# Delta rows: norm roots computed on GpSimd, the mask loaded earlier, output and key products placed anew on TensorE

## The diff under test

- From the fifth row on the two roots of a row are powers (exponents 0.5 and -0.5) on GpSimd, issued among the steps of the block inversion; ScalarE's Sqrt and VectorE's copy and reciprocal of them are left to the first four rows. The key's squares get a buffer of their own.
- ScalarE scales the first half of the previous output after the values' Silu and no longer at the start of the step, and squares the keys and queries in two halves.
- The mask `behind` is loaded at the start of the stage.
- The first turn of the output (four transposes) goes from ahead of the first wave to behind the second wave's key products. The whole output projection follows the attention; before, two of its eight heads came ahead of it.
- The 16 key and query products are dealt 8, 5, 3 to the waves and not 8, 7, 1; the eight MLP halves of the last turn 4, 4, 0 and not 3, 3, 2. In the last turn the first turn of the output stays where it was, except at its first row.

```diff
--- before.py
+++ after.py
@@ -2042,7 +2042,7 @@
 
-    FILL, FED = [0, 8, 15, 16], [0, 3, 6, 8]
+    FILL, FED = [0, 8, 13, 16], [0, 4, 8, 8]
@@ -2085,8 +2085,8 @@
         nrow = m.sb("nrow", [128, 2 * T])
-        arg = m.sb("arg", [128, 2 * H])
-        rt = m.sb("rt", [128, 2 * H])
+        arg = m.sb("arg", [128, H])
+        rt = m.sb("rt", [128, H])
         qe = m.sb("qe", [128, RING, H])
@@ -2110,6 +2110,9 @@
         behind = m.sb("behind", [128, PAIRS, T])
+        squares = m.sb("squares", [128, 2, H])
+        to_root = m.sb("to_root", [128, H])
+        to_inverse = m.sb("to_inverse", [128, H])
         x_ps = [m.ps(f"xp{i}", [128, HH, 2 * T]) for i in range(2)]
@@ -2135,7 +2138,7 @@
             def __init__(self, t, k):
-                self.n, self.two, self.four = t * RING + k, t * (RING // 2) + k // 2, t * (RING // GB) + k // GB
+                self.t, self.n, self.two, self.four = t, t * RING + k, t * (RING // 2) + k // 2, t * (RING // GB) + k // GB
                 self.half, self.pair, self.b, self.slot = k % 2, k // GB % 2, k % GB, k % RING
@@ -2296,6 +2299,7 @@
                 tokens_read(sp)
+                sp.dma_start(behind[:], dram["offblock"]).then_inc(fs["fa_in"], 16)
                 sp.wait_ge(fs["h_stored"], 16 * GROUPS)
@@ -2332,7 +2336,6 @@
                 sp.wait_ge(fs["al_stored"], 32)
-                sp.dma_start(behind[:], dram["offblock"]).then_inc(weights_in, 16)
                 for t in range(ROW_TURNS):
@@ -2463,6 +2466,8 @@
                     pe.wait_ge(s["o_done"], r.n * 2 + i + 3)
+                    if i == 0 and r.n >= 0:
+                        pe.wait_ge(s["x_kept"], r.n + 1)
                     if i == 0 and g is not None and g > 0:
@@ -2552,15 +2557,17 @@
                         project_gate(r, i)
-                    turn_output(before, 0, g)
+                    if g is not None:
+                        turn_output(before, 0, g)
                     for wave in range(WAVES):
...
                             project_kq(p, range(FILL[wave], FILL[wave + 1]))
+                        if g is None and wave == 1:
+                            turn_output(before, 0)
                         if g is not None:
...
                     turn_output(before, 1)
-                    output(before, range(0, 2))
                     if g is not None:
@@ -2571,7 +2578,7 @@
                         attend(r, i)
-                    output(before, range(2, H))
+                    output(before, range(H))
                     if g == RING - 2:
@@ -2639,6 +2646,12 @@
 
+                def square_half(p, i):
+                    act.wait_ge(s["kq_kept"], (p.n - AHEAD - 1) * 2 + i + 1)
+                    last = nc.scalar.activation(sq[:, heads[i], :], kq[:, p.half, heads[i], :], ACT.Square)
+                    if i == 1:
+                        last.then_inc(s["sq_kept"], 1)
+
                 def keep_ahead(p, before={}):
@@ -2670,11 +2683,13 @@
                     for h in range(i * HH, (i + 1) * HH):
-                        last = nc.scalar.activation(og[:, h, :], og[:, h, :], ACT.Identity, scale=rt[:, H + h:H + h + 1])
+                        last = nc.scalar.activation(og[:, h, :], og[:, h, :], ACT.Identity, scale=rt[:, h:h + 1])
                     last.then_inc(s["o_done"], 1)
...
                     act.wait_ge(s["v_kept"], r.n * 2 + 2)
+                    if r.n >= AHEAD:
+                        act.wait_ge(s["root_made"], r.n - AHEAD + 1)
                     for h in range(HH, H):
@@ -2709,12 +2724,12 @@
                     r, p, before, g = Row(t, k), Row(t, k + AHEAD + 1), Row(t, k - 1), group_of(t, k)
-                    scale_output(before, 0)
                     for i in range(2):
...
                     keep_v(r)
+                    scale_output(before, 0)
                     scale_v(r)
@@ -2723,9 +2738,10 @@
                         keep_fed(g, 0)
-                    turn_kept(before, 0)
                     if looped(t):
                         keep_kq(p, 0)
+                        square_half(p, 0)
+                    turn_kept(before, 0)
                     if g is not None:
@@ -2734,12 +2750,13 @@
                         keep_kq(p, 1)
-                        act.wait_ge(s["kq_kept"], (p.n - AHEAD - 1) * 2 + 2)
-                        square(p)
+                        square_half(p, 1)
                     for i in range(2):
                         square_output(r, i)
-                    act.wait_ge(s["arg_made"], r.n + 1)
-                    nc.scalar.activation(rt[:], arg[:], ACT.Sqrt).then_inc(s["root_made"], 1)
+                    if r.n < GB:
+                        act.wait_ge(s["arg_made"], r.n + 1)
+                        nc.scalar.activation(kn[:, r.slot, :], squares[:, r.half, :], ACT.Sqrt)
+                        nc.scalar.activation(rt[:], arg[:], ACT.Sqrt).then_inc(s["root_made"], 1)
                     if g == 0:
@@ -2775,7 +2792,14 @@
 
-                def inverses(p, lanes=slice(0, 128), late=None):
+                def roots(r):
+
+                    pool.wait_ge(s["arg_made"], r.n + 1)
+                    nc.gpsimd.tensor_tensor(rt[:], arg[:], to_inverse[:], ALU.pow).then_inc(s["rs_made"], 1)
+                    if looped(r.t):
+                        nc.gpsimd.tensor_tensor(kn[:, r.slot, :], squares[:, r.half, :], to_root[:], ALU.pow).then_inc(s["root_made"], 1)
+
+                def inverses(p, lanes=slice(0, 128), late=None, among={}):
@@ -2790,6 +2814,8 @@
                     for a in range(1, BL - 1):
+                        if a in among:
+                            roots(among[a])
                         below = BL - 1 - a
@@ -2813,6 +2839,8 @@
                 ch.link(nc.gpsimd.memset(minus[:], -1.0))
+                ch.link(nc.gpsimd.memset(to_root[:], 0.5))
+                ch.link(nc.gpsimd.memset(to_inverse[:], -0.5))
                 nc.gpsimd.memset(xo[:], 0.0)
@@ -2824,16 +2852,27 @@
                 pool.wait_ge(half_out[1], 16 * (NB - 1))
-                with pool.Fori(0, ROW_TURNS - 1) as t:
+                SOON, LATER_ON = 5, 17
+
+                def inverses_and_roots(t, k, last=4):
+
+                    inverses(Row(t, k + GB), among={SOON: Row(t, k), LATER_ON: Row(t, k + 1)})
+                    for i in range(2, last):
+                        roots(Row(t, k + i))
+
+                inverses(Row(0, GB))
+                inverses_and_roots(0, GB)
+                with pool.Fori(1, ROW_TURNS - 1) as t:
                     ch.turn(t, 2 * each, before)
-                    for k in (GB, 2 * GB):
-                        inverses(Row(t, k))
+                    for k in (0, GB):
+                        inverses_and_roots(t, k)
                 ch.turn(0, 0, before + each * 2 * (ROW_TURNS - 1))
-                inverses(Row(ROW_TURNS - 1, GB))
+                inverses_and_roots(ROW_TURNS - 1, 0, 2)
                 add_group(0)
...
                     square_hidden(g)
+                    roots(Row(ROW_TURNS - 1, g + 1))
@@ -2872,6 +2911,8 @@
                     dve.wait_ge(s["v_kept"], r.n * 2 + 1)
+                    if r.n >= AHEAD:
+                        dve.wait_ge(s["root_made"], r.n - AHEAD + 1)
                     nc.vector.tensor_tensor(sv[:, heads[0], :], sv[:, heads[0], :], kn[:, r.slot, heads[0]].unsqueeze(2).to_broadcast([128, HH, T]),
@@ -2984,7 +3025,9 @@
                     if looped(t):
-                        keep_columns(q, arg[:, 0:H], qn[:])
+                        if r.n >= 2:
+                            dve.wait_ge(s["root_made"], r.n - 1)
+                        keep_columns(q, squares[:, r.half, :], qn[:])
                     if g is not None and g > 0:
@@ -3007,15 +3050,15 @@
                         nc.vector.tensor_tensor(og[:, heads[i], :], z_ps[i][:], gw[:, heads[i], :], ALU.mult).then_inc(s["og_kept"], 1)
-                    nc.vector.tensor_tensor(arg[:, H:], ms[:], qe[:, r.slot, :], ALU.add).then_inc(s["arg_made"], 1)
+                    dve.wait_ge(s["rs_made"], r.n + 1)
+                    nc.vector.tensor_tensor(arg[:], ms[:], qe[:, r.slot, :], ALU.add).then_inc(s["arg_made"], 1)
                     residual(before)
...
                         nc.vector.tensor_copy(qe[:, r.slot, :], qn[:])
-                    dve.wait_ge(s["root_made"], r.n + 1)
-                    if looped(t):
-                        nc.vector.tensor_copy(kn[:, r.slot, :], rt[:, 0:H])
-                    nc.vector.reciprocal(rt[:, H:], rt[:, H:]).then_inc(s["rs_made"], 1)
+                    if r.n < GB:
+                        dve.wait_ge(s["root_made"], r.n + 1)
+                        nc.vector.reciprocal(rt[:], rt[:]).then_inc(s["rs_made"], 1)
                     if g == RING - 2:
@@ -3043,7 +3086,6 @@
                 dve.wait_ge(fs["vf_made"], GROUPS + 1)
-                nc.vector.memset(arg[:], 1.0)
                 nc.vector.memset(rt[:], 1.0).then_inc(s["rs_made"], 1)
@@ -3076,7 +3118,7 @@
                 decays(Row(0, AHEAD))
```

(2 more changed lines are left out.)

## The program it belongs to

```python
def l2norm(x):
    return x * jax.lax.rsqrt(jnp.sum(x * x, axis=-1, keepdims=True) + EPS)

def gated_delta_net(h, Wq, Wk, Wv, Wb, Wa, A_log, dt_bias, Wg, o_norm_w, Wo):
    q = l2norm(jax.nn.silu(h @ Wq).reshape(b, s, H, DK))
    k = l2norm(jax.nn.silu(h @ Wk).reshape(b, s, H, DK))
    v = jax.nn.silu(h @ Wv).reshape(b, s, H, DV)
    ...
    def step(Sst, inp):
        q_t, k_t, v_t, a_t, b_t = inp
        Sst = Sst * a_t[..., None, None]
        kv = jnp.einsum('bhd,bhde->bhe', k_t, Sst)
        delta = (v_t - kv) * b_t[..., None]
        Sst = Sst + jnp.einsum('bhd,bhe->bhde', k_t, delta)
        o_t = jnp.einsum('bhd,bhde->bhe', q_t, Sst) * scale
        return (Sst, o_t)
    ...
    gate = (h @ Wg).reshape(b, s, H, DV)
    o = rms_norm(o) * o_norm_w * jax.nn.silu(gate)
    return o.reshape(b, s, H * DV) @ Wo
```

## Baseline

| | |
|---|---|
| median of 3 runs | 1906.95 us (1900.0 to 1912.39) |
| the profiled execution | 1903.56 us, span 1901.8 us |
| mean granted TensorE clock | 0.905 |
| busy: PE, DVE, ACT, POOL | 1555.7, 1249.7, 1078.5, 864.1 us |
| delta rows in the trace | about 1097 to 1803 us |

### Profiler output for the unedited kernel

The page is one execution under the profiler, slowest core; times in us unless marked ns, Lnnn a source line. Parts: engine busy times, 40 slices in busy tenths (PEclk is TensorE's granted clock), DMA queues, the critical chain, the costliest instruction groups (busy, mean ns, idle before and its releaser), DMA issues. The chain is left out here.

```text
span 1901.8 us, 46570 instructions
## 1 busy us (share of the span) xinstructions
PE 1555.7 (82%) x17207; PEld 1129.3 (59%) x17207; DVE 1249.7 (66%) x3327; ACT 1078.5 (57%) x3196; POOL 864.1 (45%) x1080
## 2 busy tenths in 40 slices
PE   3788619993259975999998888999999999799888
PEld 0354319982249972565656766777777777565533
DVE  7588634544354537787876967777777777467757
ACT  2444304441124432888875657777777777777653
POOL 0237745664546641344332877617162543532223
PEclk8799759995569995999989989999999999899989
DMA  2940123423112225000003322222212132221001
GB/s 69 377 150 27 34 60 105 112 69 118 42 54 73 71 92 168 19 33 22 23 18 88 97 71 60 61 65 66 74 41 78 46 84 57 65 54 37 27 13 44
DMA packets 157680, 136.17 MB, mean 72 GB/s; under 512 B 90021, under 2 KB 130150, under 8 KB 155302
## 3 DMA queue, kind: packets, MB, share of 16 engines
q1 hardware_dynamic: 146950, 114.10, 20.5%
q0 software_dynamic: 9088, 18.70, 3.0%
q10 hardware_dynamic: 1440, 0.66, 0.1%
HBM read 76.84 MB, written 56.54 MB: 70 GB/s over the span
## 5 line engine op out<-in xcount | busy, mean ns | idle before, releaser
L847 POOL DMA_INDIRECT y<-moe_y,moe_aim x156 | 177.1, 1135 | 145.8 <-DVE moe_y L987 62.7
L2884 DVE TENSOR_TENSOR delta_sv<-delta_sv,delta_zp 32x256 f32<-32x256 f32 x384 | 160.2, 417 | 71.9 <-PE delta_zp L2453 62.1
L1809 ACT ACTIVATE field_p<-field_sp,field_nm 128x128 f32<-128x128 f32 x512 | 180.3, 408 | 6.0 <-DVE field_nm L1900 5.5
L2797 POOL TENSOR_TENSOR delta_dd<-delta_dd,delta_prod 128x30 f32<-128x30 f32 (+11 forms) x270 | 160.1, 593 | 21.2
L2795 POOL TENSOR_TENSOR delta_prod<-delta_ll,delta_dd 128x30 f32<-128x30 f32 (+11 forms) x270 | 149.2, 553 | 21.2
L2790 POOL TENSOR_TENSOR delta_dd<-delta_ll,delta_minus 128x1024 f32<-128x1024 f32 (+1 forms) x9 | 22.4, 2485 | 254.9 <-DMA delta_ll<-lanes 254.8
L1809 ACT ACTIVATION_READ_ACCUMULATOR field_p<-field_sp,field_nm 128x1 f32 x512 | 126.9, 248 | 0.0
L1910 DVE COPY field_pT<-field_ptp 128x512 f32<-128x512 f32 x128 | 84.0, 671 | 35.0 <-PE field_ptp L1659 35.0
L2869 DVE SCALAR_TENSOR_TENSOR delta_la<-delta_xp,delta_ck,delta_dc 128x256 f32<-128x256 f32 x256 | 103.0, 473 | 0.9 <-PE delta_xp L2409 0.7
L2667 ACT COPY delta_oT<-delta_wp 128x512 f32<-128x512 f32 x66 | 38.2, 578 | 99.2 <-PE delta_wp L2472 99.2
L1659 PEld LDWEIGHTS field_ptp<-w_ident,field_p 128*128 128x128 f32 x512 | 60.2, 147 | 56.3 <-issue 41.9
(11 more groups left out here) (576 smaller groups left out, 4483.4 us busy)
## 6 DMA issues: line engine op xcount, KB each, us to landing
delta_al<-alpha SPq DMA_DIRECT2D x33, 512.0 KB, 4.3
pairs<-c_none SPq DMA_DIRECT2D x16, 1032.0 KB, 17.0
moe_xg<-pairs SPq DMA_DIRECT2D x78, 129.0 KB
moe_yt<-y SPq DMA_DIRECT2D x16, 512.0 KB, 4.5
w_E<-in_E_dram SPq DMA_DIRECT2D x1, 4624.0 KB, 35.6
w_E<-in_E_dram SPq DMA_DIRECT2D x8, 578.0 KB
lanes<-delta_la SPq DMA_DIRECT2D x256, 16.0 KB, 1.6
delta_di<-inverses SPq DMA_DIRECT2D x64, 64.0 KB, 2.4
```

Of the source, the lines that this page charges most:

```text
L847: nc.gpsimd.indirect_dma_start(results, bass.IndirectOffsetOnAxis(ap=aim[:, t % AR, j:j + 1], axis=0), y[:, t % YS, j, :], None).then_inc( ...
L1809: last = nc.scalar.activation(p[:, slot, h, :], s_ps[i][:, k, :], ACT.Exp, bias=nm[:, slot, h:h + 1], accum_out=zs[:, slot, h:h + 1])
L2797: last = nc.gpsimd.tensor_tensor(dd[lanes, a + 1:, 0:a], dd[lanes, a + 1:, 0:a], pr, ALU.subtract)
L2884: nc.vector.tensor_tensor(sv[rows, two, :], sv[rows, two, :], z_ps[2 * pair // HH][rows, at, :], ALU.subtract).then_inc(s["z_kept"], 1)
```

## Measured

Faster: a run takes 1.6% less time than it did.

The changed kernel takes 1872.37 us (median of 4, 1870.22 to 1883.97) against 1903.47 us (median of 4 runs of before, 1899.67 to 1912.39): a ratio of 0.9844, 95% interval 0.9801 to 0.9888, about 30 us less. The forecast was 1891 us, 1880 to 1903.

The account below looks back on a forecast made before the run. The prediction took TensorE to set the pace in the looped rows. It summed 9 us from 24 looped rows, 5 us from the last turn and 2 us at the start to 16 us, giving 1891 us, between 1880 and 1903.

Parts of the forecast that it names:

- TensorE sets the pace: Looped rows: TensorE was taken as the bound, busy 160.70 of 174 us.
- its idle 1.7 us a row: Looped rows: only TensorE's idle time, 13.3 us in eight rows, could be given back at all.
- the estimate of 0.4 us for a looped row: Expected net gain of each of 24 looped rows, 9 us in all.
- key products 0.4 us earlier: Looped rows: TensorE's key products start some 0.4 us earlier; the moved output heads take that back.
- the two output heads, moved behind the attention: Looped rows: their move was to take back the some 0.4 us that the earlier key products give.
- the first wave and the gap ahead of the early heads: Looped rows, what is left: VectorE done earlier with its decayed products, and a 0.68 us gap before the output heads gone.
- ScalarE's relief would bring little: Looped rows: about 3.6 us a row leave ScalarE, but it has slack and TensorE's products take nearly as long.
- The gate's Silu uncovered in front of the first wave: Looped rows: the gate's Silu stays ahead of the first wave, with no transposes to cover it; no size given.
- The root on GpSimd hides: A power took 1.02 us on four columns; ScalarE needs it some 4 us after its argument, so it hides.
- The way that was named as the strongest to a slower kernel: GpSimd reaches roots late among block inversions: 1 us a row over 28 rows, 1930 us; slower by over 1%: 0.07.
- The last turn's 0.7 us a row: Last turn: attention no longer waits for the transposed output, no key work fills the place; 5 us in all.
- The mask: Start of the stage: VectorE waited until 1102.62 for the mask; loading it earlier removes some 2 us.

## Looking back

### Why the forecast was right in direction and half as large as the gain

The kernel went from 1903.47 to 1872.37 us; 1891 us was forecast. The main cause of the gain is the shorter looped step: 20.24 us and no longer 21.61, in the 19 steps from the fifth row on. It has two parts, and the larger is that ScalarE and VectorE are rid of the roots. With the powers on GpSimd and ScalarE's new order alone, TensorE's order left as it was, a step took 20.71 us, 0.90 less than before. TensorE's new order gives 0.47 us on top of that. In the last turn nearly all is the order: about 2 us come off a step, from which one new stall of some 13 us is to be taken off.

- **That TensorE sets the pace was right; that no more than its idle 1.7 us a row can be given back was not.** 1.37 us came and 0.9 us of idle time is left (7.0 us in eight rows), which together is more than 1.7. With the same 2733 matmuls in eight rows the idle time fell by 6.3 us, and the busy time too, by 4.6 us (159.3 to 154.7), of which 2.1 us lie in the output heads, now all in one piece. The rest was not taken apart, and the profile models the ends of matmuls.
- **The step that failed is the estimate of 0.4 us for a looped row.** Two of its terms came out: key products 0.4 us earlier were forecast, and the stretches from the norms to them and from them to the gate became 0.26 and 0.13 us shorter; and the two output heads, moved behind the attention, cost 0.45 us there (0.4 forecast). For what is left, the first wave and the gap ahead of the early heads, it put 0.4 us; they measured 1.44: 0.50 around the first wave (0.09 ahead of it, 0.41 behind it) and 0.94 ahead of the attention. The gap alone was 0.68 us. The error is in the heads: their move was booked as a cost only. Before, the attention stood behind the copy of the transposed output and two heads, and started 2.72 us after the third wave; now it is 1.78, though two more key products (0.45 us) come ahead of it. With the two heads alone put back ahead of the attention it was 3.17 and a step took 21.16 us, the kernel 1899.83 us: in front of the attention heads and gap cost 1.39 us, behind it the heads cost 0.45.
- **That ScalarE's relief would bring little, since ScalarE has slack, was too low as well.** It brings 0.90 us: 0.40 in the stretches from the norms to the gate and 0.50 around the first wave. What was forecast rightly is the way: VectorE's decayed products, which ended 1.0 us after the start of the first wave, now end 0.16 us ahead of it. With only the two table loads put back, and the roots left on GpSimd, the step was 20.97 us, 0.73 more, all of it between gate and first wave; the other stretches stayed short. With the roots too back on ScalarE and VectorE, they were as long as before (norms to key products 4.90 us, key products to gate 2.51, first to second wave 3.00), and VectorE's masked products started 1.63 us after the argument and not 1.0. So what sets these three is the root's way over ScalarE and VectorE, with the load for Sqrt that the root itself waits for; loads on which no root hangs don't. In that kernel a step took 22.35 us, 0.74 more than before: without the relief TensorE's and ScalarE's new order is a loss, as the scaling of the output and Silu's table load then stand in ScalarE's chain to the gate's Silu (gate to first wave 3.82 us). The Trainium skill, "ScalarE: Activation LUTs", section "What ACT_TABLE_LOAD costs", gives 1283 ns for a load and about 1380 ns more for a drain with every switch; the traces here agree on the load (1.28 us) and show no such drain, the load started 0.02 us after the instruction before it had ended.
- **The gate's Silu uncovered in front of the first wave was right.** Gate to first wave shrank only from 2.81 to 2.72 us, though four transposes (0.60 us) left it, with TensorE idle 0.73 us there.
- **The root on GpSimd hides, as forecast, in every looped row,** at times narrowly. It took 1.64 us on eight columns, and in every fourth row it ended only 0.03 us before ScalarE used it. ScalarE waited for it once, 3.5 us, in the last row.
- **The way that was named as the strongest to a slower kernel did come, in one place.** It spoke of roots in fixed places among the block inversions. (Its 28 us on top of 1907 would have been 1935 us and not 1930.) GpSimd's last block inversion is held 7.4 us longer by two roots with their waits, and VectorE then waits 11.63 us for the addition queued behind it; a step of the last turn took 33.48 us. With that one addition put among the inversions the step took 20.16 us, the last turn 12.6 us less, and the kernel 1860.86 us.
- **The last turn's 0.7 us a row was too small as well**, and here nearly all of it is the order: with that addition put earlier its eight steps took 161.8 us and not 178.3, 2.1 us each, and with all roots on ScalarE 164.6, while with the powers but TensorE's old order the final steps took 22.15 us, as before. Two heads ahead of the attention are worth 0.75 us there (21.24 against 20.49 us, final steps), and the new deal of the MLP halves, which leaves none behind the third wave, 0.9 (22.15 against 21.24).
- **The mask was right:** the stretch from VectorE's first copy to `field_alT` to the first argument is 2.3 us shorter, where 2 us were forecast. In the other kernels with the earlier load it is 0.9 to 4.5 us shorter than before.

What stays open: steps of before and of the kernel with roots on ScalarE vary (21.35 to 22.23 and 21.68 to 23.64 us), while those with the powers are nearly all alike; it was not tried why. The powers were not tried without the split squares and ScalarE's own new order, so what these bring is not shown.

### What to carry to other kernels

Ask of each instruction in an in-order queue which of its inputs really comes last: here the attention's first half needed two of four subtractions, so two heads in front of it, with a copy that they awaited, cost 1.39 us, and 0.45 behind it. When work is moved, book what it frees in the old place as well as what it costs in the new one. An order on one engine and a relief on another can be a gain together and a loss alone (0.47 us gained with the relief, 0.74 lost without), so time them apart and together, and cut the step at the busiest engine's groups to see which stretch each of them changes. When waits are put into the queue of an engine with time to spare, follow what is queued behind them at the end of the loop, where the next consumer is another one.

### What the runs showed of the hardware

A power on GpSimd with float32 operands took 1.02 us on 128x4 elements and 1.64 us on 128x8, so by estimate some 0.15 us for each further column (the difference of 0.62 us over four), about eight times as long as ScalarE's Sqrt of 0.21 us on the same eight columns without its table load. A table load took 1.28 us. Two of them in a step of the changed kernel cost 0.73 us, as one fell into a wait that ScalarE had anyway (2.35 us without it, 0.76 with it).
